# A split output product in a cross attention, and the next layer's weights loaded during it

### What is the reference?

```python
# layer 0, cross attention: 16 heads of 64, 8 batches, 256 context rows and 64 latents each
q = lat @ Wq;  k, v = split(concat([x, lat]) @ Wkv)
out = softmax(q k^T * scale) @ v          # per head
x = x_in + out @ Wout                     # the output product
# layer 0, self attention: linear, with elu(.)+1 feature maps, then a gated FFN
qp, kp = elu(q) + 1, elu(k) + 1           # "phi" below
attn = (qp @ (kp^T v)) / (qp . sum(kp) + eps)
x = layer_norm(x + attn, g1, b1)
ffn = (silu(x @ Wg + bg) * (x @ Wu + bu)) @ Wd + bd
out = layer_norm(x + ffn, g2, b2)
```

### Which lines change?

In the cross attention, the output product takes split operands: ScalarE stores the high part of `o`, VectorE the remainder; the same pair splits each `wo`, loaded one step ahead. In the self attention, the loads move to tensors that exist before the cross attention and are issued early in it; ScalarE casts the high parts of the weights, and VectorE subtracts for the low ones.

```diff
@@ cross_attention_0 @@
-        u_T, o_T = sb("u_T", [P, C, 2, 2, P]), sb("o_T", [P, 2, P])
+        u_T, o_T, wo_parts = sb("u_T", [P, C, 2, 2, P]), parts("o_T", [P, 2, P]), parts("wo_parts", [P, 2, D])
...
-                        if not (begins and half == 0):
-                            passes(y_mm, 2 * (kk + half))
-                            load_w(wo, 3, 2 * jj + half, wo_loaded)
+                        passes(wo_lo, kk + half + 1)
+                        load_w(wo, 3, 2 * jj + half + 1, wo_loaded)
...
                 load_x(4, TILES, x_rest)
+                prefetch(sp)
...
                 def add_out(U, half):
                     if half == 0:
-                        pe.wait_ge(wo_loaded, 16 * (U // 2 + 1))
-                    pe.wait_ge(o_sb, U + 1)
+                        pe.wait_ge(wo_lo, U // 2 + 1)
+                    pe.wait_ge(o_lo, U + 1)
                     for pair in range(2):
-                        last = nc.tensor.matmul(y_ps, o_T[:, pair, :], wo[:, pair, :], start=pair == 0, stop=pair == 1)
+                        last = split_matmul(nc, y_ps, [t[:, pair, :] for t in o_T], [t[:, pair, :] for t in wo_parts], pair == 0, pair == 1)
...
                 def store_o(U):
                     act.wait_ge(o_mm, U + 1)
-                    nc.scalar.copy(o_T[:, :, :].rearrange("p r n -> p (r n)"), o_ps).then_inc(o_sb, 1)
+                    nc.scalar.copy(o_T[0][:, :, :].rearrange("p r n -> p (r n)"), o_ps).then_inc(o_sb, 1)
+
+                def split_wo_hi(kk):
+                    act.wait_ge(wo_loaded, 16 * (kk + 1))
+                    if not (isinstance(kk, int) and kk == 0):
+                        act.wait_ge(y_mm, 2 * kk)
+                        act.wait_ge(wo_lo, kk)
+                    nc.scalar.copy(wo_parts[0][:, :, :], wo[:, :, :]).then_inc(wo_hi, 1)
...
+                        if m % 4 == 1:
+                            split_wo_hi(2 * j + t // 4)
                         if m % 4 == 3:
...
+                def rest_of_o(U):
+                    dve.wait_ge(o_sb, U + 1)
+                    remainder(nc.vector, o_T[1][:, :, :].rearrange("p r n -> p (r n)"), o_ps, o_T[0][:, :, :].rearrange("p r n -> p (r n)")).then_inc(o_lo, 1)
...
                         rest_of_qk(BODY * LOOP // 2 * gg + m // 2 + 1)
+                        if not (begins and m < 2):
+                            rest_of_o(BODY * LOOP // 2 * gg + m // 2 - 1)
...
+                        if m % 4 == 1:
+                            kk = 2 * j + t // 4
+                            dve.wait_ge(wo_hi, kk + 1)
+                            remainder(nc.vector, wo_parts[1][:, :, :], wo[:, :, :], wo_parts[0][:, :, :]).then_inc(wo_lo, 1)
                         tile_stats(i + 1, (at + 1) % 2)
@@ self_attention_0, GpSimd @@
                 invert(0, 0)
-                for n, (raw, hi, lo) in enumerate(W_PARTS):
-                    pool.wait_ge(w_hi, n + 1)
-                    remainder(nc.gpsimd, lo, raw, hi).then_inc(w_lo, 1)
                 invert(1, 0)
...
@@ VectorE @@
                 x_norm(0)
-                dve.wait_ge(w_loaded, 16 * 4)
-                for raw, hi, _ in W_PARTS:
-                    nc.vector.tensor_copy(hi, raw).then_inc(w_hi, 1)
+                for n, (raw, hi, lo) in enumerate(W_PARTS):
+                    dve.wait_ge(w_hi, n + 1)
+                    remainder(nc.vector, lo, raw, hi).then_inc(w_lo, 1)
+                dve.wait_ge(loaded, all_loaded)
                 phis(0)
...
@@ TensorE @@
-                pe.wait_ge(qkv_loaded, 16 * 2)
+                pe.wait_ge(loaded, all_loaded)
@@ ScalarE @@
+                act.wait_ge(loaded, all_loaded)
+                for raw, hi, _ in W_PARTS:
+                    nc.scalar.copy(hi, raw).then_inc(w_hi, 1)
                 keep(xT, 2, x_turned, 1, xT_ready)
...
@@ perceiver @@
-        cross_attention_0(nc, a, k, x_sb)
-        self_attention_0(nc, a, k, x_sb)
+        with ExitStack() as held:
+            early, prefetch, loaded, all_loaded = prefetch_attention_0(nc, held, a)
+            cross_attention_0(nc, a, k, x_sb, prefetch)
+            self_attention_0(nc, a, k, x_sb, early, loaded, all_loaded)
```

More of the change, by code:

```diff
@@ L152, in constants, with cross_attention_0 @@
     return k
-def cross_attention_0(nc, a, k, x_sb):
+def cross_attention_0(nc, a, k, x_sb, prefetch):
     ctx = ExitStack()
@@ L221, in cross_attention_0 @@
         e_T_mm, e_T_hi, e_T_lo, u_mm, u_sb, o_mm, o_sb, y_mm, y_added = (sem(n) for n in ("e_T_mm", "e_T_hi_sb", "e_T_lo_sb", "u_mm", "u_sb", "o_mm", "o_sb", "y_mm", "y_added"))
+        o_lo, wo_hi, wo_lo = sem("o_lo_sb"), sem("wo_hi"), sem("wo_lo")
         dve_step, pool_step = sem("dve_step"), sem("pool_step")
@@ L315, in _ @@
                 sp.wait_ge(wk_loaded, 16 * (1 + loads))
+                sp.wait_ge(wo_loaded, 16 * (1 + loads))
                 sp.wait_ge(moved, 64 * (STEPS // BODY))
@@ L719, in _ @@
                         slot(gg, m)
+                rest_of_o(UNITS - 1)
                 dve.wait_ge(y_mm, UNITS)
@@ L816, in width, with prefetch_attention_0, sb, load @@
     return min(P, FFN - P * f)
-def self_attention_0(nc, a, k, x_sb):
+def prefetch_attention_0(nc, ctx, a):
+    def sb(name, shape):
+        return ctx.enter_context(nc.sbuf_tensor("s0_" + name, shape, F32))
+    full, short = P * (FC - 1), width(FC - 1)
+    qkv_bias = a["L0_attn_bqkv"]
+    early = dict(wqkv=sb("wqkv", [P, C, 3 * D]), wg=sb("wg", [P, C, FFN]), wu=sb("wu", [P, C, FFN]), wd=sb("wd", [P, FC, D]),
+                 bqk=sb("bqk", [P, 4]), bg=sb("bg", [P, FC]), bu=sb("bu", [P, FC]))
+    for n in ("bv", "bd", "g1", "b1", "g2", "b2"):
+        early[n] = sb(n, [P, D])
+    loaded = ctx.enter_context(nc.semaphore("s0_weights_loaded"))
+    LOADS = 5 + 6 + 4 + 1
+    def load(sp):
+        sp.dma_start(early["wqkv"][:, :, :], a["L0_attn_Wqkv"].rearrange("(c p) n -> p c n", p=P)).then_inc(loaded, 16)
+        sp.dma_start(early["bqk"][:, :], qkv_bias[0:4 * P].rearrange("(c p) -> p c", p=P), allow_slow_non_contiguous=True).then_inc(loaded, 16)
+        sp.dma_start(early["bv"][:, :], row(qkv_bias)[:, 4 * P:6 * P].to_broadcast([P, D])).then_inc(loaded, 16)
+        for name in ("bd", "g1", "b1", "g2", "b2"):
+            sp.dma_start(early[name][:, :], row(a["L0_attn_" + name]).to_broadcast([P, D])).then_inc(loaded, 16)
+        for name in ("bg", "bu"):
+            sp.dma_start(early[name][:, 0:FC - 1], a["L0_attn_" + name][0:full].rearrange("(f p) -> p f", p=P), allow_slow_non_contiguous=True).then_inc(loaded, 16)
+            sp.dma_start(early[name][0:short, FC - 1:FC], a["L0_attn_" + name][full:FFN].rearrange("(p f) -> p f", f=1), allow_slow_non_contiguous=True).then_inc(loaded, 16)
+        sp.dma_start(early["wg"][:, :, :], a["L0_attn_Wg"].rearrange("(c p) n -> p c n", p=P)).then_inc(loaded, 16)
+        sp.dma_start(early["wu"][:, :, :], a["L0_attn_Wu"].rearrange("(c p) n -> p c n", p=P)).then_inc(loaded, 16)
+        sp.dma_start(early["wd"][:, 0:FC - 1, :], a["L0_attn_Wd"][0:full, :].rearrange("(f p) n -> p f n", p=P)).then_inc(loaded, 16)
+        sp.dma_start(early["wd"][0:short, FC - 1, :], a["L0_attn_Wd"][full:FFN, :]).then_inc(loaded, 16)
+    return early, load, loaded, 16 * LOADS
+def self_attention_0(nc, a, k, x_sb, early, loaded, all_loaded):
     ctx = ExitStack()
@@ L833, in self_attention_0 @@
         bank = [ctx.enter_context(nc.psum_tensor(f"s0_bank{i}", [P, 512], F32)) for i in range(8)]
-        wqkv, wg, wu = sb("wqkv", [P, C, 3 * D]), sb("wg", [P, C, FFN]), sb("wu", [P, C, FFN])
-        wd = sb("wd", [P, FC, D])
+        wqkv, wg, wu, wd = (early[n] for n in ("wqkv", "wg", "wu", "wd"))
         w_gu = parts("w_gu", [P, 2, C, FC * P])
         w_down = parts("w_down", [P, FC, D])
-        bqk = sb("bqk", [P, 4])
-        bg, bu = sb("bg", [P, FC]), sb("bu", [P, FC])
-        bv, bd, g1, b1, g2, b2 = (sb(n, [P, D]) for n in ("bv", "bd", "g1", "b1", "g2", "b2"))
+        bqk, bg, bu, bv, bd, g1, b1, g2, b2 = (early[n] for n in ("bqk", "bg", "bu", "bv", "bd", "g1", "b1", "g2", "b2"))
         same_batch = sb("same_batch", [P, P])
@@ L851, in self_attention_0 @@
         stats, mv, rstd = sb("stats", [P, 3, G4, 6]), sb("mv", [P, 3, G4, 2]), sb("rstd", [P, 3, G4])
-        qkv_loaded, w_loaded, gains_loaded, cleared, mask_ready = sem("qkv_loaded"), sem("w_loaded"), sem("gains_loaded"), sem("cleared"), sem("mask_ready")
+        cleared, mask_ready = sem("cleared"), sem("mask_ready")
         stat_ready, rstd_ready = [sem(f"stat_ready{n}") for n in range(3)], [sem(f"rstd_ready{n}") for n in range(3)]
@@ L873, in self_attention_0 @@
         with nc.Block() as block:
[L875 to L889, removed]
             @block.gpsimd
@@ L925, in _ @@
                 invert(0, 0)
-                for n, (raw, hi, lo) in enumerate(W_PARTS):
-                    pool.wait_ge(w_hi, n + 1)
-                    remainder(nc.gpsimd, lo, raw, hi).then_inc(w_lo, 1)
                 invert(1, 0)
```

(14 more changed lines are left out.)

### What did one profiled run look like?

One profiled execution on the slowest core, in us unless ns is written; L12 is line 12 of the kernel. 1 busy time (PEld: TensorE's weight loads), 2 busy tenths in 40 slices (PEclk: granted clock), 3 DMA queues, 4 the chain that ended last, 5 costly groups with the idle time before them and its releaser, 6 DMA issues. The chain is left out here.

```text
span 1921.4 us, 36896 instructions
## 1 busy us (share of the span) xinstructions
PE 1726.2 (90%) x12461; PEld 1493.1 (78%) x12462; DVE 1265.2 (66%) x3223; ACT 844.2 (44%) x1945; POOL 554.8 (29%) x622
## 2 busy tenths in 40 slices
PE   4999999999999999996899678899797899858997
PEld 3999999998999899994677568889553456557997
DVE  7888888887888788885466456446444488852332
ACT  3666665655566566662443134444232233312232
POOL 4111111111111111113233374465211455412332
PEclk8999999999999999997899869999899799958999
DMA  4121212211122112212000010000651400081110
GB/s 127 45 62 61 61 59 61 56 56 49 56 59 61 40 60 61 62 59 80 1 0 0 0 45 5 18 23 0 195 173 37 168 1 0 0 285 40 54 50 26
DMA packets 84561, 110.45 MB, mean 57 GB/s; under 512 B 10188, under 2 KB 62455, under 8 KB 84281
## 3 DMA queue, kind: packets, MB, share of 16 engines
q1 hardware_dynamic: 80746, 99.58, 16.6%
q0 software_dynamic: 2944, 8.13, 1.4%
q10 hardware_dynamic: 720, 0.79, 0.1%
HBM read 97.46 MB, written 7.21 MB: 54 GB/s over the span
## 5 line engine op out<-in xcount | busy, mean ns | idle before, releaser
L108 POOL TENSOR_SCALAR x_rstd<-x_mv 128x1 f32<-128x1 f32 (+1 forms) x71 | 19.4, 274 | 668.7 <-DVE x_mv L84 668.5
L477 ACT CAST x_e_T_hi<-x_e_T_ps 128x384 fp32r<-128x384 f32 x256 | 110.5, 483 | 230.5 <-PE x_e_T_ps L324 230.4
L124 DVE TENSOR_TENSOR x_e_T_lo<-x_e_T_ps,x_e_T_hi 128x384 fp32r<-128x384 f32 x256 | 130.8, 552 | 75.4 <-ACT x_e_T_hi L477 74.3
L485 ACT ACTIVATE x_e<-x_s_ps,x_neg_max 128x320 f32<-128x320 f32 x258 | 136.2, 528 | 92.3 <-DVE x_neg_max L586 88.2
L336 PE MATMUL x_s_ps<-x_xn_T_hi,x_qk_hi 128*128 128x320 f32 x516 | 172.6, 334 | 4.1 <-DVE x_qk_lo L124 4.1
L336 PE MATMUL x_s_ps<-x_xn_T_hi,x_qk_lo 128*128 128x320 f32 x516 | 161.4, 313 | 0.0
L336 PE MATMUL x_s_ps<-x_xn_T_lo,x_qk_hi 128*128 128x320 f32 x516 | 161.2, 312 | 0.0
L411 PE MATMUL x_u_ps<-x_e_T_hi,x_xn_hi 128*128 128x256 f32 x512 | 151.0, 317 | 0.0
L586 DVE TENSOR_REDUCE x_neg_max<-x_s_ps 128x1 f32<-128x320 f32 x258 | 125.4, 486 | 23.1 <-PE x_s_ps L336 21.8
L411 PE MATMUL x_u_ps<-x_e_T_hi,x_xn_lo 128*128 128x256 f32 x512 | 132.4, 281 | 0.0
L2650 ACT ACTIVATE m_xT<-m_bank,m_b 128x128 f32 x184 | 50.1, 384 | 148.1 <-PE m_bank L2598 148.1
(11 more groups left out here) (446 smaller groups left out, 4948.0 us busy)
## 6 DMA issues: line engine op xcount, KB each, us to landing
m_w<-L_ffn_W SPq DMA_DIRECT2D x16, 1024.0 KB, 15.5
x_wq_raw<-w SPq DMA_DIRECT2D x34, 256.0 KB, 3.4
x_raw<-ctx SPq DMA_DIRECT2D x66, 128.0 KB, 2.1
x_wv<-w SPq DMA_DIRECT2D x32, 256.0 KB, 3.0
x_wo<-w SPq DMA_DIRECT2D x32, 256.0 KB, 2.6
x_wk<-w SPq DMA_DIRECT2D x32, 256.0 KB, 2.8
x_keys_T<-ctx_T SPq DMA_DIRECT2D x4, 2048.0 KB, 10.0
x_rows<-ctx SPq DMA_DIRECT2D x4, 2048.0 KB, 15.8
```

Of the source, the lines that this page charges most:

```text
L108: step.wait(nc.gpsimd.tensor_scalar(rstd[:, 0:n], mv[:, 0:n, 1], EPS, 1.0, ALU.add, ALU.mult))
L124: return eng.tensor_tensor(lo, x, hi.bitcast(F32), ALU.subtract)
L477: nc.scalar.copy(e_T[0][:, :, h, :], e_T_ps[:, h, 0:3 * P].rearrange("p (c n) -> p c n", c=3)).then_inc(e_T_hi, 1)
L485: nc.scalar.activation(e[:, h, :], s_ps[:, h, 0:ALLK], ACT.Exp, bias=neg_max[:, h:h + 1], accum_out=total[:, h:h + 1]).then_inc(exp_ready, 1)
```

### What were the times without the change?

| | |
|---|---|
| time, median of three runs | 1917.83 us (1914.47 to 1919.18) |
| the profiled execution's own time | 1923.1 us |
| its span | 1921.4 us |
| TensorE matmuls busy | 1726.2 us (90%) |
| VectorE busy | 1265.2 us (66%) |
| ScalarE busy | 844.2 us (44%) |
| GpSimd busy | 554.8 us (29%) |

### Faster or slower?

The edit saved 1.1% of the run time.

The changed kernel takes 1894.9 us (median of five, 1891.17 to 1903.93) against 1917.83 us: by the medians 23 us less. Over all runs the ratio is 0.9893, 95% interval 0.9866 to 0.9919, so 15 to 26 us faster.

The account below looks back on a forecast made before the run. The prediction took TensorE to set the pace where the change acts first, and summed 1917.8 - 6 (output product) + 1 (VectorE's added work, early transfers) - 5 (self attention) = 1908 us, between 1898 and 1918.

Parts of the forecast that it names:

- TensorE sets the pace, so a shorter output product pays in full: Cross attention: TensorE busy 195.6 of 200 us, so each shorter output product saves 0.1 us, times 64 units: 6 us.
- VectorE's added work should fit, with perhaps 1 us lost: Cross attention: VectorE's added subtractions, 1 to 1.5 us in about 24 us, should fit; perhaps 1 us lost.
- The rival that the prediction named: Cross attention: VectorE delays the softmax in one slot of four, 13 us lost, about 1920 us; no separate chance given.
- In the self attention VectorE waits for the weights and casts, and the maps come 5.3 us late; nothing takes that back: Self attention: with weights present and ScalarE casting, TensorE resumes 5.3 us earlier and nothing behind takes it back; 5 us counted.
- The loads queued early were to cost part of that 1 us: Cross attention: perhaps 1 us lost in the tightest slots or while the early transfers are queued.

### Why the forecast fell short

The change brought 23 us where 10 were forecast. The main cause of the difference, and the largest piece of the outcome, is where the loop of the cross attention came to lie in TensorE's code, worth about 9 us. The forecast counted in that layer only the shorter output product and VectorE's added work; what the added instructions do to the loop it put at nothing, and that is the step that put the time outside its range. The split output product makes the part written out ahead of the loop 60 instructions longer (15 products with four instructions more). Before, TensorE stopped twice at each of the loop's two jumps back, without waiting for any other engine, 1.78 + 2.62 us and 1.12 + 2.88 us; after, once, 1.53 and 1.57 us. The kernel before with nothing but 32 idle instructions ahead of that loop stopped once at each jump, 1.37 and 1.25 us, and took 1907.85 us, ratio 0.9953 (0.994 to 0.9967): 9 us gained with the output product in fp32. The changed kernel with its loop moved to 256 instructions behind the place of before had the double stops again, the second ones 2.66 and 2.94 us. Its loop is 64 instructions longer, so the jump itself lay 320 behind, which points to the loop's start as what counts. Each second stop costs more than its 2.6 to 2.9 us, because the clock falls with it: for 3 us behind the first of them the granted clock was 0.50 (1.2 GHz), and the scores' matmuls followed each other every 0.27 us instead of every 0.15 us. The 31 slots behind the second jump took 204.1 us with a second stop of 2.88 us and 200.0 us without.

One queue of instruction packets moved 1.43 MB in 87 pieces of 16.4 KB in the kernel before, one every 13.5 us in the steady loop. TensorE's records there number 3,832 in 206.8 us, about 250 in 13.5 us, so this queue seems to bring its code. One such packet began 0.5 us after the transposes behind the first jump, and TensorE went on 1.5 us after it had ended. The Trainium skill, "Runtime: NRT & Kernel Launch", section "Instruction fetch mechanics", says that code is fetched in blocks of 16 KiB or 256 instructions, and that a jump out of the blocks at hand waits for a fetch. The size agrees with the packets here, and the wait with the stops at each jump. The same section calls the crossing of a block's border "mostly hidden"; here it was not, if the second stops of 2.6 to 2.9 us are such a border a few instructions behind the jump's target. That they hang on the loop's place is shown by the two moved loops; that a fetch is what TensorE waits for is argued from the packets.

The steps, one by one:

- The added instructions and the loop: no term of the sum stood for them. Measured: 9 us, by the moved loop of the kernel before. This is the step that failed by most.
- TensorE sets the pace, so a shorter output product pays in full, 0.1 us each and 6 us in all: this failed too. The product did get shorter, by 0.16 us (slot of 5.39 to 5.23 us), which over 64 units would be 10 us. It paid in full only in 24 of the 128 slots, those written out ahead of the loop behind the first eight: 50.52 instead of 51.21 us per eight slots. In the 96 slots of the loop, eight took 51.14 us instead of 51.21. Against the kernel before with its loop moved, which has the same stops, the changed kernel's layer is 1.8 us shorter in the traces: 2 us instead of the 5 that were forecast for product and VectorE together.
- VectorE's added work should fit, with perhaps 1 us lost: this is why it failed. The work was as estimated, 1.2 us per four slots (42.63 to 45.04 us busy in eight). But in one slot of eight of the loop, VectorE's remainder of the query product came too late for the scores. TensorE's weight loads waited 0.5 us for it each time, 7.3 us in fourteen places, most of the 8 us that the shorter product should have given in the loop. In the written-out part there is no such wait in those 24 slots, with VectorE just as busy. In the loop it idles 2.34 us per eight slots for its own results instead of 0.98 us; that this is what makes it late is read from the trace and not tested. The rival that the prediction named, VectorE late in one slot of four and 13 us lost, was near in kind and about twice too large, and it struck another operand than the softmax's.
- In the self attention VectorE waits for the weights and casts, and the maps come 5.3 us late; nothing takes that back: right in the wait and its cause. With this part alone the kernel took 1910.64 us, ratio 0.9972 (0.9959 to 0.9985), 5 us. With the loads early but VectorE and GpSimd splitting as before it took 1911.09 us, so the early arrival is the cause, and the move to ScalarE and VectorE brings nothing that can be measured.
- What the forecast left out there: the clock. Before, TensorE idled 3.87 us ahead of the products that use the maps, and they ran at 1.2 GHz, 3.79 and 3.80 us. With 32 transposes put into that gap, they took 2.05 and 2.01 us, and the kernel 1913.4 us, ratio 0.9988 (0.9978 to 0.9998). The early maps close the same gap. How much of the clock's fall the kernel pays differs between executions: with the self attention as before, the way from its start to its first gate product took 47.4 us in one kernel's trace, 46.8 and 44.4 us in two others, and 39.0 us in that of the changed kernel. So a trace of before can show 8 us to be gained here where the times show 5. That the times came out at just the 5 us of the forecast, though the clock was not in it, is in part luck.
- The loads queued early were to cost part of that 1 us: no sign of it; the first slot starts within 0.1 us of before.

Added up by the times: 9 us from the place of the loop, 5 us from the self attention, and what the split product adds beyond its place. With the split product alone the kernel took 1903.12 us, ratio 0.9932, that is 13 us; against the 9 us of the place alone this leaves 4 us, with an uncertainty as large. The traces give 2 us at most for it in its own layer. That is 16 to 18 us of the 20 (by the ratio) or 23 (by the medians) measured; the rest stays open. The changed kernel with its loop moved back to double stops took 1925.66 us, but started 16.3 us late for the 196 instructions that moved it. Without these it would stand at 1909.4 us (an estimate), 7.5 us below the kernel before and close to the 1908 us forecast. By that pair the place is worth more than 9 us, up to 14.5, of which the trace shows 9.7 in the layer. So the direction was forecast rightly, but the largest part of the gain came from something that the forecast did not contain.

What the change does to other loops was not varied. Outside this loop TensorE has one stop on "issue" of more than 0.25 us behind the cross attention, 0.8 us long, and it is the same in every kernel.

### What carries over to other kernels?

Where an engine that sets the pace waits on "issue" just behind a loop's jump, compare the stops before and after any edit of its code. Here a change that moved the loop's start by a few dozen instructions was worth more than the work that it saved. Test a gain by moving the loop with idle instructions at a place where the engine waits anyway, and try that as a remedy by itself.

A shorter step of the engine that sets the pace pays only as long as those that feed it have idle time in each slot; read that slot by slot, not from the mean busy share, and in the loop as well as in the part written out ahead of it: here the same code idled longer in the loop. Loads that a layer needs in its middle can stand in the layer before; here who prepared them mattered less than that they were there.

### What did the runs show of the hardware?

- A jump back cost TensorE 1.1 to 2.0 us without work, in every kernel measured, and 2.6 to 2.9 us more where one transpose could be made before the next stop. Moving the loop by 32 instructions, or by the 60 of the split product, took the second stops away; moving it by 256 brought them back, 2.66 and 2.94 us against 2.62 and 2.88.
- On VectorE, an instruction that waits for the one before it started later inside the loop than in the same code written out: 0.63 against 0.52 us from start to start for two steps of a layer norm, and 2.34 against 0.98 us idle per eight slots.
- An increment of a semaphore on TensorE is not free: 196 in a row followed each other every 0.15 us, and the first transpose came at 32.7 instead of 16.4 us.
- VectorE's two casts of `wd` took 6.31 us in the kernel before and 1.01 us in the kernel with early loads and the old split, though GpSimd's subtraction for `wg` was under way in both (from 892.32 and from 883.62 us); in the second, it was GpSimd's subtraction that took 4.32 instead of 3.40 us. No run tells what decides which engine waits.
